# A transformer layer on eight cores: q's down-projection weights fetched behind the sixth row tile, two row tiles one weight quarter sooner

### What is the reference?

```python
x = x + attn(layernorm(x))          # x: 4 x 2048 x 2048 f32
x = x + ffn(layernorm(x))           # 5632 hidden, integer weights, not touched here

def attn(x, w_dq, g_q, w_uq, w_dkv, w_kr, g_kv, w_uk, w_uv, w_o):
    q = rmsnorm(x @ w_dq, g_q) @ w_uq           # w_dq: 2048 x 768
    kv = rmsnorm(x @ w_dkv, g_kv)               # w_dkv: 2048 x 512
    k_nope, v = kv @ w_uk, kv @ w_uv            # 16 heads
    k_pe = x @ w_kr                             # w_kr: 2048 x 64
    q_pe, k_pe = rope(q_pe), rope(k_pe)
    return softmax(causal((q_nope @ k_nope.T + q_pe @ k_pe.T) * scale)) @ v @ w_o
```

### What was edited?

Tile 2's rows wait for quarter 0 of `wkvr` in place of quarter 1, tile 3's for quarter 2 in place of quarter 3. The transfers of `wcq` wait for the landing of tile 5 (`x_slot(5)` is 1) in place of the kv projection of tile 0. No operation is added or removed.

```diff
@@ sync_program
     for n in range(2, NT):
         if n < 4:
-            e.wait_ge(*s.wkvr_in[2 * n - 3].at("kvr"))
+            e.wait_ge(*s.wkvr_in[2 * n - 4].at("kvr"))
         elif n < 8:
             e.wait_ge(*s.act.at("h", n - 4))
@@ gpsimd_program
-    e.wait_ge(*s.pe.at("kv", 0))
+    e.wait_ge(*s.x_in[x_slot(5)].at(5))
     for i in range(4):
         e.dma_start(out=m.wcq[:, 4 * i:4 * i + 4, :], in_=d.w_cq[:, 4 * i:4 * i + 4, :]).then_inc(*s.wcq_in[i].dma("cq"))
     e.wait_ge(*s.pe.at("kv", 5))
```

### What did one profiled run look like?

One profiled execution on the slowest core, in us unless ns is written; L12 is line 12 of the kernel. 1 busy time (PEld: TensorE's weight loads), 2 busy tenths in 40 slices (PEclk: granted clock), 3 DMA queues, 4 the chain that ended last, 5 costly groups with the idle time before them and its releaser, 6 DMA issues.

```text
span 1716.2 us, 26199 instructions; the slowest of 8 cores (1709.4 to 1716.2 us)
## 1 busy us (share of the span) xinstructions
PE 1610.2 (94%) x9108; PEld 801.6 (47%) x9108; DVE 626.9 (37%) x1121; ACT 451.9 (26%) x761; POOL 170.6 (10%) x513
## 2 busy tenths in 40 slices
PE   3689999999998999999999999999999999999996
PEld 2355544455555555444444444444444444444442
DVE  5555437444444442543222222222222221423412
ACT  3454435666666664222000000000000000000000
POOL 1000003123233322001000000000000000201201
PEclk9799999999999999999999999999999999999998
DMA  8751042102121115557444444444444445847642
GB/s 198 193 129 69 2 74 38 26 14 39 26 38 26 26 28 140 194 179 235 147 147 147 147 154 160 157 161 154 147 148 147 148 159 184 244 161 236 191 126 74
DMA packets 34990, 215.04 MB, mean 125 GB/s; under 512 B 5296, under 2 KB 5296, under 8 KB 13232
## 3 DMA queue, kind: packets, MB, share of 16 engines
q1 hardware_dynamic: 23840, 164.33, 27.7%
q0 software_dynamic: 11024, 49.03, 13.6%
HBM read 219.34 MB, written 16.78 MB: 138 GB/s over the span
## 4 chain that ended last, share of the span: by engine, by line
PE 88%; DMA 4%; DVE 3%; issue 2%; ACT 1%; POOL 0%; DVEq 0%; ACTq 0%; POOLq 0%; SPq 0%
PE ps_gate__56 L1346 9%; PE ps_up__59 L1346 9%; PE ps_gate__58 L1346 9%; PE ps_up__57 L1346 9%; PE ps_f__48 L678 3%; DMA x<-x_oth 3%; PE ps_kv__27 L499 2%; PE ps_v__28 L550 2%; PE ps_x__42 L762 2%; PE ps_cq__30 L514 2%; PE ps_x__41 L762 1%; PE ps_y__64 L1400 1%; PE ps_y__62 L1400 1%; PE ps_y__66 L1400 1%; PE ps_y__60 L1400 1%
## 5 line engine op out<-in xcount | busy, mean ns | idle before, releaser
L1419 DVE TENSOR_SCALAR ring<-stg 128x2048 bf16<-128x2048 int32 x132 | 156.9, 1220 | 164.2 <-PE ps_y__67 L1400 118.7
L1346 PE MATMUL ps_gate__56<-h2T,ring 128*128 128x512 bf16 x704 | 155.7, 379 | 1.5 <-ACT h2T L1481 1.3
L1346 PE MATMUL ps_up__57<-h2T,ring 128*128 128x512 bf16 x704 | 155.7, 379 | 0.0
L1346 PE MATMUL ps_up__59<-h2T,ring 128*128 128x512 bf16 x704 | 155.5, 379 | 0.0
L1346 PE MATMUL ps_gate__58<-h2T,ring 128*128 128x512 bf16 x704 | 155.5, 379 | 0.0
L1451 DVE SCALAR_TENSOR_TENSOR act<-ps_up__59,sup_c__7,gate 128x1024 bf16<-128x1024 f32 x22 | 28.2, 1284 | 225.4 <-PE ps_up__59 L1346 225.4
L1451 DVE SCALAR_TENSOR_TENSOR act<-ps_up__57,sup_c__7,gate 128x1024 bf16<-128x1024 f32 x22 | 28.2, 1284 | 221.7 <-PE ps_up__57 L1346 221.7
L1346 PEld LDWEIGHTS ps_gate__56<-h2T,ring 128*128 128x128 bf16 x704 | 68.6, 98 | 84.5 <-issue 1.7
L1346 PEld LDWEIGHTS ps_up__59<-h2T,ring 128*128 128x128 bf16 x704 | 69.0, 98 | 83.0
L1346 PEld LDWEIGHTS ps_gate__58<-h2T,ring 128*128 128x128 bf16 x704 | 69.0, 98 | 83.0
L1346 PEld LDWEIGHTS ps_up__57<-h2T,ring 128*128 128x128 bf16 x704 | 68.8, 98 | 83.1
(11 more groups left out here) (315 smaller groups left out, 2570.5 us busy)
## 6 DMA issues: line engine op xcount, KB each, us to landing
stg<-wg SPq DMA_DIRECT2D x44, 1024.0 KB, 8.3
stg<-wu SPq DMA_DIRECT2D x44, 1024.0 KB, 6.8
stg<-wd SPq DMA_DIRECT2D x44, 1024.0 KB, 6.7
x<-x_oth SPq DMA_DIRECT2D x8, 1024.0 KB, 11.4
x<-x_own SPq DMA_DIRECT2D x8, 1024.0 KB, 8.2
x1t<-x_own SPq DMA_DIRECT2D x8, 1024.0 KB, 6.2
x_scr<-x1t POOLq DMA_DIRECT2D x8, 1024.0 KB, 4.2
x1r<-x_scr POOLq DMA_DIRECT2D x32, 256.0 KB, 7.0
```

The costliest lines, as they stand in the source:

```text
L1346: i = t.matmul(pp[:, nt * 512:(nt + 1) * 512], m.ring[g % RING][:, c * 128:(c + 1) * 128], m.h2T[:, c:c + 1, nt * 512:(nt + 1) * 512], sta ...
L1419: v.tensor_scalar(m.ring[i % RING][:, :], m.stg[i % STG][:, :], -128.0, None, ALU.add).then_inc(*dve.up("cast", i))
```

### How long did it take before?

| what | value |
|---|---|
| times, median and range of 3 runs | 1717.4 us, 1717.3 to 1942.74 |
| the profiled execution's own time | 1717.75 us |
| its span, slowest core | 1716.2 us (all cores 1709.4 to 1716.2) |
| TensorE busy | 1610.2 us, 94% of the span |
| VectorE, ScalarE, GpSimd busy | 626.9, 451.9, 170.6 us |
| share of the chain that ended last: TensorE, DMA, VectorE | 88%, 4%, 3% |
| TensorE busy by 40ths of the span, first four | 3, 6, 8, 9 tenths |
| DMA busy by 40ths of the span, first four | 8, 7, 5, 1 tenths |
| rows of the other half: transfers, size, median time to landing | 8, 1024 KB, 11.4 us |
| `wcq`, first 120 us: transfers, size, median time to landing | 4, 768 KB, 23.6 us |
| `wkvr`, first 120 us: transfers, size, median time to landing | 4, 576 KB, 14.9 us |
| `wuv`, first 120 us: transfers, size, time to landing | 1, 2048 KB, 18.1 us |

### What was predicted before the run?

In the first 80 us the kernel waits for rows and these for the DMA engines; afterwards TensorE bounds it. Savings of 11.5 + 4 = 15.5 us, less 1.5 us given back, led to 1703.4 us, range 1697 to 1712.

### Faster or slower?

The kernel now needs 0.67% less time.

The changed kernel took 1706.01 us (median of 4 runs, 1705.82 to 1706.3) against 1717.35 us before: a ratio of 0.9933, 95% interval 0.9918 to 0.9949, so about 11 us faster.

What follows compares the result with a forecast made beforehand.

Steps and rivals of the forecast that it cites:

- Term 1: Between the kv projections of tiles 4 and 5: without the wait for tile 6, 11 to 12 us saved, counted 11.5.
- Term 2: Tiles 2 and 3 issued one kv weight quarter sooner, about 3 and 5 us; 4 us counted before the first kv rows.
- Term 3: Tiles 7 to 9 share with q's weights, some 10 us a tile against TensorE's 7; 1.5 us taken off.
- The way to the other side: Tiles 8 and 9 delayed as tile 6 was, both savings lost, last kv weight quarter late; kernel ends near 1721 us.
- its smaller part: At the kv weights' last quarter: it comes some 4 us late behind the earlier rows.
- what follows the stage shifts whole: After the opening stage: the rest is bound by TensorE and shifts whole.

Runs made afterwards that it cites:

- the rows half alone: Against the kernel before, only tiles 2 and 3 released a quarter sooner, q's weights still behind the first kv projection: 1716.58 us, ratio 0.9987.

### Why was the prediction right in its main point, and one term too large?

**The main cause.** Before, the 3 MB of q's weights left as soon as the first kv projection was done and shared the 16 DMA engines with the rows of tiles 3 to 6, although they are first used at tile 8. Tile 6 took 32.00 us to land and VectorE sat 10.68 us waiting for it. VectorE takes tile 6's moments before it writes tile 3's kv rows, so TensorE sat 9.71 us as well. With the weights moved behind tile 5 and nothing else changed the kernel took 11.0 us less (8.6 to 13.6), and on no core did VectorE wait for tile 6; the whole change took 11.3 us off the median. With one quarter of the weights held back from the old place, the mean wait fell from 9.1 to 4.4 us and the kernel took 4.1 us less, so the delay goes with the bytes that share. That the engines were full shows in the windows view of the kernel before (start and end, length, busy time and count of PE, PEld, DVE, ACT, POOL, then the granted clock, DMA share, GB/s): 0.93 of their time from 20 to 42 us, 0.99 from 42 to 70.

```profile
20.00:42.00 22.00, 12.28 (x80) 7.11 (x80) 11.44 (x23) 7.52 (x9) 2.12 (x4) 0.86 0.93 221
42.00:70.00 28.00, 19.09 (x159) 11.40 (x159) 12.46 (x37) 13.53 (x22) 0.00 (x0) 0.80 0.99 217
```

**Term 1, the wait for tile 6: 11.5 us forecast, right.** It was read as the step between the kv projections of tiles 4 and 5 (18.5 us) less an undisturbed step (7 us). After, that step is 7.0 us. The prediction asked what a stretch would be without its wait, not how long the wait is (9.71 us): TensorE had also slowed down. The windows view of 62 to 95 us shows it, first the kernel before:

```profile
62.00:95.00 33.00, 19.36 (x174) 12.08 (x175) 17.89 (x47) 15.35 (x27) 0.53 (x1) 0.79 0.63 173
```

and the kernel after:

```profile
62.00:95.00 33.00, 24.58 (x237) 14.93 (x238) 20.15 (x61) 21.86 (x40) 0.54 (x1) 0.94 0.92 206
```

The granted clock averaged 0.79 of 2.4 GHz before and 0.94 after; from 74 to 82 us, behind the idle time, it was 0.50 before (the lower level, 1.2 GHz) and 1.00 after. There turning tile 6 took 1.86 us before and 1.05 after, and tile 5's kv projection, begun at 81.89, took 4.55 us before and 3.62 after. A part of the 11.5 us came back at once: the next step, from tile 5 to tile 6, was 6.3 us before and is 7.0 after, so up to tile 6 the term is worth 10.8 us.

**Term 2, the rows one quarter sooner: 4 us forecast, mis-sized.** This is the step that failed: tiles 2 and 3 were to leave 3 and 5 us sooner, and as VectorE needs tile 3 before the first kv rows, 4 us of that were counted on the path. In the mean of the eight cores they left 3.5 and 3.3 us sooner. With the rows half alone the kernel took 2.2 us less (0.7 to 4.0); on top of the moved weights the times can't tell it from nothing, nor from 2 us (0.9936 without it, 0.9933 with it, each known to about 0.15%, and on different chips). The starts of tile 8's kv projection on one chip put it near 1 us: in the mean of the eight cores, one execution each, 94.0 us with the weights moved alone, and 92.8 with tiles 2 and 3 early as well and q's weights behind tile 9. Two things were overlooked. The engines were already full: in the mean of the eight cores tile 2 left 3.5 us sooner and took 2.6 us longer (12.7 for 10.1), and TensorE's waits for the kv weights, which it shared the engines with, grew from 0.4 to 1.8 us. And tile 3's landing wasn't waited for in the first place: on every core of both kernels VectorE goes from tile 2 through the sine tables and takes tile 3's moments with no wait for rows ahead of them (on the slowest cores at 38.80 before, 38.31 after).

The Trainium skill says in "DMA: Bandwidth & Descriptors", section "Issuing engines are not separate DMA queues", that transfers started from different engines run on the same 16 DMA engines and interleave. The traces agree: tile 6 took 32.00 us while q's weights were in flight, and with one quarter of them held back the mean wait for it was 4.7 us shorter. The same page of the Trainium skill, in "Rules for kernel authors", advises to issue a DMA early and to wait for it late where it is to overlap with compute, because its fixed setup cost is then overlapped. Here 3 MB issued early cost 11.0 us, so for this stretch, with the engines full, the measurement decides otherwise.

**Term 3, 1.5 us given back by sharing with tiles 7 to 9: not seen.** It was expected that these tiles, at some 10 us each beside q's weights, would fall behind TensorE's 7 us a tile. On all eight cores VectorE never waited for them, TensorE never waited for q's weights, and with q's weights behind tile 9 the stage up to tile 8 was no faster (tile 8's kv projection at 93.50 us against 93.71). The danger lies one tile further: with q's weights that late, the value weights behind them took 28.3 us in place of 18.2, tile 10 beside them took 20.53 us to land, and the gain shrank from 11 to 8.1 us.

**The sum.** 11.5 + 4 - 1.5 gave 14 us and 1703.4 us; measured were 11.3 us and 1706.01 us. That the two lie so near is in part luck: term 2 was too large and term 3 took off something that was not there, and the two errors partly cancel. The way to the other side that was named, tiles 8 and 9 delayed in turn, didn't happen; its smaller part, the kv weights' last quarter coming late, did, by some 1.4 us of TensorE's wait (2.0 on the slowest cores), which is within term 2. That what follows the stage shifts whole held: 1611.4 us from tile 8's kv projection to the end before, 1610.6 after.

### What carries over to other kernels?

Where the DMA engines are full, as here, a load's place in the order is worth more than its early start: sort the loads by when they are first needed, and put a large one that is needed late behind the rows that the next engine waits for, but look for what it then meets, since the bytes have to pass somewhere. The place was a window here: behind tile 5 gained 11 us, behind the first projection cost them, behind tile 9 gave 3 us of them back at tile 10, it seems by way of the value weights that follow on the same queue. And before an earlier issue is counted as a gain, check that something waits for that landing, and that the engines have room while it flies.

### What did the runs show of the hardware that had not been expected?

The queue that converts f32 to bf16 took 40.6% of 120 us of the 16 engines for 7.60 MB, 6.4 us a MB by the bytes that the profile counts; the row queue took 36.8% for 14.34 MB, 3.1 us a MB. The lines of the kernel before:

```profile
q0 software_dynamic: 1296, 7.60, 40.6%
q1 hardware_dynamic: 2736, 14.34, 36.8%
```

The converted weights are written at half their size, so by bytes read the two cost about the same (3.2 and 3.1 us a MB). A megabyte of converted bf16 is thus worth two megabytes of rows when a queue is planned.

The eight cores, which run the same program, can differ by nearly as much as the whole change is worth: with one quarter of q's weights held back, tile 6's moments began between 61.1 and 69.8 us and the spans were 1705.3 to 1713.9 us, and the time is that of the slowest. Why the cores differ stays open.
